# Column-major key and value windows, value loads in 14 KB runs spread over the batches, and moved side work in a windowed-attention and top-2 expert kernel

### What is the reference?

```python
q = x @ wq.T + bq; k = x @ wk.T + bk; v = x @ wv.T + bv          # x: after _ln_c
k_unf = _unfold(k); v_unf = _unfold(v)                           # 7x7 neighbours, zero padded
logits = jnp.einsum('ndhw,ndkhw->nkhw', q, k_unf) * scale
attn = jax.nn.softmax(logits, axis=1)
out = jnp.einsum('nkhw,ndkhw->ndhw', attn, v_unf) @ wo.T + bo
x = x + out
t = _ln_t(x)
top2_vals, top2_idx = jax.lax.top_k(softmax(t @ gate_w + gate_b), 2)
x = x + sum over the two experts e of  p_e * (gelu(t @ W1[e] + b1[e]) @ W2[e] + b2[e])
```

### What does the change do?

Keys lie in SBUF by column and in the column by row (`KFLAT = KCOLS * KROWS`), so that the 100 positions of a window are numbered column by column; the mask follows. The padded values in HBM are stored so that columns with the same remainder modulo 4 lie behind one another in a row (`[VROWS, QS, VI, C]`); for one position of the window, the values of all 14 tiles are then one run of 14 x 256 fp32. The ten DMAs that load a band's windows each carry one column of the window (10 rows x 14 KB) and not one row; they are issued two at a time, each two behind another score batch: groups 0 and 1 late in the band before, groups 2, 3 and 4 within the band itself. The side work moves: the turning of the first layer norm from k = 0 to k = 5 of the band before, its statistics and its scaling to earlier places on VectorE, the residual sum and the second layer norm's statistics two places later. The four indirect DMAs that dispatch a band's tokens are issued one to a batch (k = 3, 4, 5, and 1 of the next band) and not two and two, and `xn2` and `pos` have four buffers, so that the second layer norm waits for the dispatch of four bands ago, not of two.

```diff
-    KFLAT = (KROWS + 1) * PW
+    KCOLS = W + 2 * HALO
+    KFLAT = KCOLS * KROWS
...
-        v_pad = nc.dram_tensor("v_pad", [FLAT, C], F32).ap()
+        VI = NT + 2
+        VROW = QS * VI
+        VROWS = NIMG * (H + HALO) + HALO
+        v_pad = nc.dram_tensor("v_pad", [VROWS, QS, VI, C], F32).ap()
...
-        xn2 = sb("xn2", [P, 2, 2, ROW])
-        pos = sb("pos", [P, 2, 4], mybir.dt.int32)
+        xn2 = sb("xn2", [P, 4, 2, ROW])
+        pos = sb("pos", [P, 4, 4], mybir.dt.int32)
...  SyncE (DMA issues)
+            def load_windows(b, group):
+                w_at = b.row(NB) * (VROW * C)
+                for c in range(KS * group // 5, KS * (group + 1) // 5):
+                    sp.dma_start(v_win[KS * c:KS * c + KS, b.parity],
+                                 bass.AP(v_pad.tensor, w_at + ((c + 1) % QS * VI + (c + 1) // QS) * C,
+                                         [[VROW * C, KS], [C, NT], [1, C]])
+                                 ).then_inc(v_window_loaded[b.parity], 16)
...
+                if j.inside:
+                    for group in range(2, 5):
+                        for count in due(scores_made, j.lin(BATS, group - 1), sp):
+                            sp.wait_ge(scores_made, count)
+                        load_windows(j, group)
                 b = j.at(2)
...
-                    v_at = (b.row(NB) + HALO) * (PW * C)
+                    v_at = (b.row(NB) + HALO) * (VROW * C) + C
                     for h in range(2):
                         for r in range(2):
                             sp.dma_start(
-                                bass.AP(v_pad.tensor, v_at + ((2 * h + r) * PW + HALO) * C, [[C, W], [1, C]]),
+                                bass.AP(v_pad.tensor, v_at + (2 * h + r) * VROW * C, [[C, NT], [VI * C, QS], [1, C]]),
                                 v_sb[r * W:(r + 1) * W, b.parity, h, :]).then_inc(v_stored[b.parity], 16)
                 b = j.at(1)
...
                     for count in due(values_weighted, j.lin(BATS), sp):
                         sp.wait_ge(values_weighted, count)
-                    w_at = b.row(NB) * (PW * C)
-                    for r in range(KS):
-                        sp.dma_start(v_win[KS * r:KS * r + KS, b.parity],
-                                     bass.AP(v_pad.tensor, w_at + r * PW * C, [[C, KS], [QS * C, NT], [1, C]])
-                                     ).then_inc(v_window_loaded[b.parity], 16)
+                    for group in range(2):
+                        for count in due(scores_made, j.lin(BATS, 5 + group), sp):
+                            sp.wait_ge(scores_made, count)
+                        load_windows(b, group)
...  TensorE
-                    if k == 0 and n.inside:            # turn(xn) of band j+2
-                        ...
+                    n3 = j.at(3)
+                    if k == 5 and n3.inside:           # turn(xn) of band j+3, after the output projection
+                        ...
-                        row = j.key_row(NB) * PW
+                        row = j.key_row(NB)
...
-                                keys = bass.AP(k_pad[:].tensor, row + (g * KFLAT + 2 * QS * pair + QS * t), [[G * KFLAT, P], [PW, KS], [1, KS]])
+                                keys = bass.AP(k_pad[:].tensor, row + (g * KFLAT + (2 * QS * pair + QS * t) * KROWS), [[G * KFLAT, P], [KROWS, KS], [1, KS]])
...  VectorE
-                if at == 1 and o.inside:               # x1_sb: residual sum
+                if at == 3 and o.inside:
-                if at == 3 and o.inside:               # second norm: statistics, then aggregate 4, variance 5
+                if at == 5 and o.inside:               # then 6, 7
-                if at == 11 and n2.inside:             # v_sb
+                if at == 13 and n2.inside:
...
-                    for count in due(tokens_dispatched[o.parity], o.turn(64)):
-                        dve.wait_ge(tokens_dispatched[o.parity], count)
+                    for count in due(tokens_dispatched[o.slot(4)], o.turn(64, ring=4)):
+                        dve.wait_ge(tokens_dispatched[o.slot(4)], count)
-                if at == 13 and n3.inside:             # first norm: statistics, then 14, 15
+                if at == 8 and n3.inside:              # then 11, 12
-                if at in (21, 22) and n3.inside:       # first norm: scaling
-                    h = at - 21
+                if at in (17, 18) and n3.inside:
+                    h = at - 17
...  ScalarE: keys into k_pad
-                            dst = bass.AP(k_pad[:].tensor, (n2.key_row(NB) + HALO) * PW + (g * KFLAT + HALO),
-                                          [[G * KFLAT, P], [PW, ROWS], [1, W]])
+                            dst = bass.AP(k_pad[:].tensor, n2.key_row(NB) + HALO + (g * KFLAT + HALO * KROWS),
+                                          [[G * KFLAT, P], [1, ROWS], [KROWS, W]])
...  GpSimd
-                    if k in (1, 2) and n1.inside:      # q_bd, one channel group each
-                        g = k - 1
+                    if k in (0, 2) and n1.inside:
+                        g = k // 2
-                    if k == 4 and n3.inside:           # rs1
+                    if k == 3 and n3.inside:
-                    o = j.at(-3)
-                    if k in (3, 4) and o.inside:
+                    o = j.at(-4 if k == 1 else -3)
+                    if k in (1, 3, 4, 5) and o.inside:
...
-                        h = k - 3
-                        for i in range(2):
+                        for h, i in (((0, 0), (0, 1), (1, 0))[k - 3] if k > 1 else (1, 1),):
                             pool.indirect_dma_start(
-                                slots, ..., xn2[0:HT, o.parity, h, :], None)
+                                slots, ..., xn2[0:HT, o.slot(4), h, :], None)
...
-    kr, kc = _np.divmod(_np.arange(KK), KS)
+    kc, kr = _np.divmod(_np.arange(KK), KS)
```

More of the change, by code:

```diff
@@ L278, in build @@
         x1_stored = [sem(f"x1_stored{p}", 16 * NBANDS // 2) for p in range(2)]
-        tokens_dispatched = [sem(f"tokens_dispatched{p}", 64 * NBANDS // 2) for p in range(2)]
+        tokens_dispatched = [sem(f"tokens_dispatched{p}", 64 * NBANDS // 4) for p in range(4)]
         scores_made = sem("scores_made", NBAT)
@@ L426, in _ @@
             sp.dma_start(id_sb[:], ident).then_inc(weights_loaded, 16)
-            n_vz = 16 * (2 + NIMG + 1)
+            n_vz = 16 * (4 + NIMG + 1)
             def load_second(e, done):
@@ L446, in body @@
                     vt = v_pad.tensor
[L447 to L451, removed]
+                    n0 = VROWS // 2
+                    for lo, hi in ((0, n0), (n0, VROWS)):
+                        for at in (VI * C, (VI - 1) * C):
+                            sp.dma_start(bass.AP(vt, lo * VROW * C + at, [[VROW * C, hi - lo], [VI * C, HALO], [1, C]]),
+                                         zero_sb[0:hi - lo, :].rearrange("p (a c) -> p a c", a=HALO)).then_inc(v_pads_stored, 16)
+                    for count in due(v_pads_stored, 64, sp):
                         sp.wait_ge(v_pads_stored, count)
                     for n in range(NIMG + 1):
-                        sp.dma_start(bass.AP(vt, n * (H + HALO) * PW * C, [[HALO * C, PW], [1, HALO * C]]),
-                                     zero_sb[0:PW, :]).then_inc(v_pads_stored, 16)
+                        sp.dma_start(bass.AP(vt, n * (H + HALO) * VROW * C, [[HALO * C, VROW], [1, HALO * C]]),
+                                     zero_sb[0:VROW, :]).then_inc(v_pads_stored, 16)
                     sp.dma_start(out[NTOK:NTOK + PAIR].rearrange("(h p) c -> p h c", p=P),
@@ L511, in _ @@
             sp.wait_ge(table_steps, 1)
-            for p in range(2):
+            for p in range(4):
                 sp.wait_ge(tokens_dispatched[p], totals[id(tokens_dispatched[p])])
@@ L552, in _ @@
                 pe.wait_ge(weights_loaded, count)
-            for count in due(buffers_cleared, 2):
+            for count in due(buffers_cleared, 3):
                 pe.wait_ge(buffers_cleared, count)
@@ L576, in body @@
                     n, o, g3 = j.at(2), j.at(-2), j.at(-3)
-                    if k == 0 and n.inside:
[L578 to L584, removed]
                     if j.inside:
@@ L672, in body @@
                             pe.wait_ge(ln1_turned_high, count)
-                        turn(xn2[:, o.parity], ps_tr).then_inc(ln2_turned, 1)
+                        turn(xn2[:, o.slot(4)], ps_tr).then_inc(ln2_turned, 1)
                     if k == 2 and n.inside:
@@ L705, in body @@
                         mm.then_inc(attention_projected, 1)
+                    n3 = j.at(3)
+                    if k == 5 and n3.inside:
+                        for count in due(ln1_done, n3.lin(2, 2)):
+                            pe.wait_ge(ln1_done, count)
+                        for count in due(ln2_turned_kept, j.lin(1, -1)):
+                            pe.wait_ge(ln2_turned_kept, count)
+                        for count in due(k_kept, n3.lin(1)):
```

(50 more changed lines are left out.)

### Where does the old version spend its time?

One profiled execution on the slowest core, in us unless ns is written; L12 is line 12 of the kernel. 1 busy time (PEld: TensorE's weight loads), 2 busy tenths in 40 slices (PEclk: granted clock), 3 DMA queues, 4 the chain that ended last, 5 costly groups with the idle time before them and its releaser, 6 DMA issues.

```text
span 2063.5 us, 71635 instructions
## 1 busy us (share of the span) xinstructions
PE 1789.7 (87%) x25216; PEld 1542.5 (75%) x25217; DVE 1100.1 (53%) x4030; ACT 924.4 (45%) x3389; POOL 1126.7 (55%) x1166
## 2 busy tenths in 40 slices
PE   2678888989889888888888797299999999999996
PEld 2467777767777677677677676289999999999996
DVE  3245665657666556555555554544454444544443
ACT  1334444545454445444444444244444444444443
POOL 0344666656666566655565565544555555555554
PEclk8677999999999999988988897599999999999998
DMA  2686776777676667776676765567777777777774
GB/s 86 111 126 130 134 142 133 151 131 147 134 145 136 127 137 141 138 124 119 130 129 124 135 123 108 157 154 155 159 163 162 158 159 161 164 161 157 159 164 80
DMA packets 248061, 286.59 MB, mean 139 GB/s; under 512 B 23961, under 2 KB 212697, under 8 KB 247536
## 3 DMA queue, kind: packets, MB, share of 16 engines
q1 hardware_dynamic: 206528, 228.02, 51.8%
q0 software_dynamic: 41280, 55.11, 17.7%
HBM read 200.36 MB, written 85.19 MB: 138 GB/s over the span
## 4 chain that ended last, share of the span: by engine, by line
DMA 35%; PE 23%; issue 19%; POOL 8%; DVE 7%; SPq 6%; ACT 1%; POOLq 1%; DVEq 0%; ACTq 0%
DMA out<-f_y,f_id 20%; DMA v_win<-v_pad 8%; DMA slots<-xn,pos 5%; PE ps_s L603 4%; PE ps_o L629 3%; PE ps_vy L703 3%; PE ps_qk L564 3%; PE ps_vy L663 3%; POOL out L1280 2%; DMA v_pad<-v_sb 2%; PE ps_t L613 2%; PE ps_vy L687 2%; SPq L497 2%; PE ps_qk L571 2%; POOL slots L1247 2%
## 5 line engine op out<-in xcount | busy, mean ns | idle before, releaser
L1280 POOL DMA_INDIRECT out<-f_y,f_id x212 | 344.7, 1626 | 351.1 <-DMA out<-f_y,f_id 283.4
L1208 POOL TENSOR_TENSOR s_sb<-s_sb,rs 128x300 f32<-128x300 f32 x336 | 194.9, 580 | 454.4 <-DVE rs L969 450.2
L1083 ACT ACTIVATE s_sb<-ps_s,mx 128x100 f32<-128x100 f32 x784 | 264.3, 347 | 328.6 <-DVE mx L957 323.7
L730 PE MATMUL pf_h<-f_xT,f_w 128*128 128x256 f32 x1696 | 384.9, 380 | 3.9 <-DMA f_w<-in_W 2.5
L730 PEld LDWEIGHTS pf_h<-f_xT,f_w 128*128 128x128 f32 x1696 | 314.7, 190 | 43.6 <-DMA f_w<-in_W 2.9
L629 PEld LDWEIGHTS ps_o<-pT,v_win 100*32 100x32 f32 x12544 | 151.1, 118 | 209.6 <-issue 133.9
L629 PE MATMUL ps_o<-pT,v_win 100*32 100x16 f32 x12544 | 184.5, 190 | 134.2 <-issue 42.3
L1041 DVE CAST f_hh<-f_h 128x512 fp32r<-128x512 f32 x212 | 106.3, 501 | 314.0 <-ACT f_h L1170 312.0
L1170 ACT ACTIVATE f_h<-pf_h,b_sb 128x256 f32<-128x256 f32 x424 | 178.0, 471 | 183.7 <-PE pf_h L730 102.4
L1247 POOL DMA_INDIRECT slots<-xn,pos x224 | 221.0, 987 | 58.1 <-issue 52.9
L757 PE MATMUL pf_y<-w_hi,f_hh 128*128 x848 | 244.1, 288 | 0.2 <-DVE f_t L1059 0.2
(11 more groups left out here) (134 smaller groups left out, 3734.9 us busy)
## 6 DMA issues: line engine op xcount, KB each, us to landing
v_win<-v_pad SPq DMA_DIRECT2D x560, 140.0 KB
f_w<-in_W SPq DMA_DIRECT2D x106, 512.0 KB, 4.1
f_x<-slots SPq DMA_DIRECT2D x106, 272.0 KB, 3.0
x_in<-in_x SPq DMA_DIRECT2D x56, 224.0 KB
v_pad<-v_sb SPq DMA_DIRECT2D x224, 56.0 KB
x_res<-in_x SPq DMA_DIRECT2D x56, 224.0 KB
out<-x_sb SPq DMA_DIRECT2D x56, 224.0 KB
slots<-xn,pos POOLq DMA_INDIRECT x224
```

The lines of the kernel that those rows point to most:

```text
L730: mm = pe.matmul(pf_h[2 * n.parity + half][:, k, :], f_w1[:, n.slot(4), c, P * hc:P * hc + P], f_xT[:, n.parity, c, :], start=(c == 0), st ...
L1083: mm = act.activation(s_sb[:, kb, t, :], ps_s[kb % 2][:, t], ACT.Exp, bias=mx[:, kb, t:t + 1], accum_out=sm[:, kb, t:t + 1])
L1208: pool.tensor_tensor(s_sb[:, kb, 0:n, :], s_sb[:, kb, 0:n, :], rs[:, kb, 0:n].unsqueeze(2).broadcast_to([P, n, KK]), ALU.mult).then_inc(pr ...
L1280: pool.indirect_dma_start(out, bass.IndirectOffsetOnAxis(ap=f_id[:, i.slot(4), h, :], axis=0), f_y[:, i.parity, h, :], None, compute_op=AL ...
```

### How long did it take before?

| | |
|---|---|
| the three runs, us | 2040.57, 2047.64, 2060.72 |
| profiled execution, its own time, us | 2065.29 |
| its span in the trace, us | 2063.5 |
| mean granted TensorE clock | 0.915 |
| TensorE matmul busy, us (share of the span) | 1789.7 (87%) |
| VectorE, ScalarE, GpSimd busy, us | 1100.1, 924.4, 1126.7 |
| packets of all DMAs; those under 2 KB | 248061; 212697 |
| hardware DMA queue, share of 16 engines | 51.8% |

### What was expected?

TensorE was taken to bound the attention part, 1,225 of 2,063 us. Direct gain 25 + 20 = 45 us, a little from the clock; three quarters of a 70 us check, 52 us, was expected: 1995 us, range 1948 to 2034.

### Did it help?

Slower: a run takes 3.9% more time than it did.

The changed kernel takes 2123.81 us (median of four, 2120.79 to 2132.53) against 2044.11 us for the kernel before in the same runs: a ratio of 1.039, interval 1.031 to 1.047. It is slower by about 80 us, where 1995 us was forecast.

A forecast was written before the change was run, and what follows sets the result against it.

The forecast's parts named there:

- its idle time and its clock: In the attention part, TensorE's idle time and what the clock loses by it were all that was left to win.
- most of 28.7 us back: TensorE's wait for value windows: 14 KB runs replacing 1 KB pieces should take most of its 28.7 us.
- the direct gain: In the attention part: about 25 us plus 20 us, 45 us, from shorter TensorE waits, before the clock's little addition.
- VectorE's 104 us: VectorE's 104.4 us wait before the second norm for dispatches of two bands ago; nearly all was to go.
- a third of 67.5 us of TensorE's waits back: TensorE's waits for low part, turned probabilities and first norm: about a third back, about 20 us, through VectorE's shorter wait.
- 96 us of recorded waits: TensorE's waits in attention: low part 31.0, turned probabilities 29.5, value windows 28.7, first norm 7.0 us.
- a share of the gain: Clock in the attention part: adds a little; all matmuls at the better stretch's rate would save 70 us, direct gain included.
- its strongest rival: Last windows of a band land late: TensorE waits 1.5 us in 56 bands, 84 us, giving about 2,085 us; slower 0.07.
- a chance of 0.07: Whole kernel: the chance given to being slower by over 1%, against 0.79 for faster by over 1%.

### Why was the prediction wrong?

**What bounds the kernel.** The prediction said that TensorE bounds the attention part and that its idle time and its clock are what can change. That held: the loop over the bands grew from 1221 to 1306 us, 45 us of it idle time of TensorE and 40 us the same 20,220 matmuls at a granted clock of 0.86 instead of 0.90.

**The window loads (forecast: most of 28.7 us back).** This is the first step that failed: the direct gain counted about 25 us for the 14 KB runs, from how fast the loads run, and nothing against it for when they are asked for. TensorE's wait for the value windows rose from 28.7 to 81.8 us (from 65 to 1290 us; to 104.2 us over the whole loop). The change issues the last six of ten loads about 11 to 13 us before the first weighting of the values (the last one 10.8 us before it, and 16.3 us before it in the kernel before), and in the band looked at a load landed 12.5 us after its issue. With all ten loads asked for in the band before and nothing else altered, the wait fell to 25.7 us and the kernel from 1.039 to 1.019 times the kernel before. That is the main cause that the runs settle: the late asking is about half of the loss.

**Why the long runs did not make room for it.** A band's windows took 17.9 us from first issue to last landing in 1 KB runs and, asked for at the same place, 17.3 us in 14 KB runs. Both forms have ten rows outermost, and both run on ten DMA engines: each load raised its semaphore eleven times in the trace, ten engines and one lump, and from 65 to 1290 us 14,336-byte packets were in flight during 785 us, ten at once in 480 of them and eleven in 2. The Trainium skill, "DMA: Bandwidth & Descriptors", section "Why a DMA increments its semaphore by 16 and not by 1", says that a DMA runs on the largest number of engines, at most 16, that divides the slowest dimension of both sides, which is 10 here; the trace agrees. Long runs are not worthless: late loads cut into 1 KB runs made the kernel 1.058 times the one before, not 1.039.

**VectorE's 104 us (forecast: a third of 67.5 us of TensorE's waits back).** The wait did go, and two small waits of TensorE went with it: that for the low part of the head outputs from 31.0 to 3.1 us, that for the first norm from 7.0 to none. But the third wait in the 67.5 us, for the turned probabilities, rose from 29.5 to 94.6 us, which the prediction left out because it priced only what the new order removes. Four buffers alone, on the kernel before, took away VectorE's wait and made the kernel 1.011 times as long, so that wait by itself was worth nothing to TensorE.

**The idle time that the sum left out.** The prediction counted 96 us of recorded waits. TensorE was idle for 171 us in that loop, and another 74 us of it stood in gaps that nothing in the profile releases, most of them gaps in which it waited for its own instructions. They fell to 6.7 us in the changed kernel and hid half of what the two grown waits cost. Three pairs of kernels differ in nothing but when the window loads are issued: the changed kernel, the same with q_bd back in its old batch, and the same with the gate steps moved behind the second maximum. With all ten loads asked for in the band before, the gaps were 43.9, 85.7 and 78.0 us; with the late loads 6.7, 9.3 and 17.4 us, each read from one execution. So asking late also gives something back, and undoing it returns less than the window wait says. How the loads act on these gaps is not shown.

**What the new order adds.** The new places of the side work, with the old layouts and the old loads, cost as much as the whole change: 1.038 times the kernel before, a loop of 1305 us. In each band a four-element VectorE product lasts 2.8 us instead of 1.1, until the residual bias and q_bd on GpSimd have ended, with the next maximum behind it. The Trainium skill, "SBUF — State Buffer", section "Who interferes with whom", says that a VectorE instruction with two SBUF inputs contends with a GpSimd instruction that reads SBUF, and that the port pair they share is an exclusive lock; the ends in the trace agree, 705.18 us for the product and 705.15 for q_bd. That this held product is what costs the other half is not shown. With q_bd back in its old batch the four-element product shrank to 1.2 us and the wait for the turned probabilities to 25.7 us, but the window wait rose to 145.0 us, another VectorE operation was held in its place, and the time stayed at 1.040. With the gate steps moved behind the maximum and the windows early, two other waits appeared (47.4 and 24.1 us) and the kernel was slower, 1.041. With q_bd back and the windows early too, it stood at 1.028: 53.7 us of the wait for the turned probabilities went, and 63 us of window waits and instruction gaps came in their place. Which part of the new order costs the second half stays open.

**The layouts.** They are not free or a gain by themselves: alone they made 1.030. There the dispatches landed later (12.2 us after the last issue, not 10.2), VectorE, with two buffers, stood 178.0 us for them and not 104.4, and TensorE stood 70.9 us at the low part and not 31.0; that this is the whole of the cost is not shown. With the new order and its four buffers beside them they gained 1.9%, from 1.038 to 1.019, windows loaded early in both. The forecast added the terms; these do not add. The part that it did not see at all was a gain, 24 us ahead of the loop.

**The clock.** The prediction gave the clock a share of the gain. It has about half of the loss. Of the gaps of TensorE over 2 us in the loop, 20 of 20 before and 21 of 24 after were followed by a stretch at the lower of the clock's two levels, 1.2 GHz; the loop had 33 such stretches, 255 us in all, before, and 68, 378 us, after. The granted clock of the loop fell from 0.90 to 0.86.

**The way to the other side.** The prediction named late windows as its strongest rival, 1.5 us a band, 84 us, and gave being slower a chance of 0.07, which was too low. The rival's size was near: they cost 53 us more in waits than before from 65 to 1290 us and 75 us more over the loop, and 33 us (by the medians) to 41 us (by the ratios) of time when undone. Its reason was half right: the loads were asked for late, but they spread over ten engines just as before.

### What carries over to other kernels?

Before pricing a faster transfer, write down when it is issued, how long it takes from issue to landing, and when it is needed; a load that fills 17 to 18 us of a 22 us period has no room to be asked for later, however long its runs are. Price what a new order adds at each place as carefully as what it removes: an operation of another engine beside a short one in front of the critical chain is such a cost, and moving it only picks the next one to be held. Add up the idle time of the engine that bounds the kernel and see how much of it the listed waits explain: what nothing releases is idle time too, and a change can move it. Where two waits alternate in one period, undoing one of them can show nothing while the other takes over; undo them together, and expect halves of a change not to add.

### What did the runs show of the hardware?

Ahead of the loop, the kernel before filled whole pad rows of `v_pad` with zeros by five DMAs of 59 rows of 3 KB, and SyncE stood at their issue and at the next one. First the kernel before, then the changed one, whose DMAs have 64 rows (start us, us, then the instruction):

```profile
18.97 15.41 SPq L454 DMA_DIRECT2D v_pad<-zero_sb  x5
34.43 10.89 SPq L456 DMA_DIRECT2D out<-zero_sb  x1
```

```profile
21.56 3.43 SPq L467 DMA_DIRECT2D v_pad<-zero_sb  x5
25.04 0.94 SPq L469 DMA_DIRECT2D out<-zero_sb  x1
```

With 59 rows the 3,072-byte packets ran in single file (1.03 in flight on average from 21.5 to 49.5 us, one every 0.12 us, the last over at 55.9 us); with 64 rows 13.7 were in flight and all were over at 28.5 us. By the section of "DMA: Bandwidth & Descriptors" named above, in the Trainium skill, 59 is prime and leaves one engine, and the trace agrees. The loop starts at 61.8 us before and at 44.3 us with the layouts alone, and still at 63.4 us with the side work alone, so 17.5 of the 24 us belong to the layouts, where no term of the forecast had looked for them.

Two smaller costs of the layouts: ScalarE's writing of the keys with a stride of 62 elements takes 0.67 us and not 0.45, and the issue of one store of v, whose target now has two outer dimensions, 0.82 us on average and not 0.48.

The gaps of TensorE that nothing releases stand at fixed places. In the kernel before, 19 of them from 65 to 1290 us are over 1.5 us long, 65 us together. In the order of TensorE's matmuls and weight loads, all 19 end at an instruction whose number leaves 193 or 194 when divided by 256, and so do all 12 with the windows early and all 21 with q_bd put back too. In the same stretch the queue named "instruction" carried 162 packets of 16,384 bytes, one for some 250 instructions of TensorE, and each of the 19 gaps ended 2.4 to 4.0 us after such a packet had started. So in these gaps TensorE waited for the next block of its program. Why a block comes late at some places and not at others is not shown.
